# GRU, latent attention and ternary FFN on eight cores: rounding pass's DMAs on SyncE, loads in small pieces, fp16 products in the last two tiles, another order of steps

## The chip, the cores and the metric

One Trainium2 chip, one program on its 8 cores, no traffic between them. Core `c` works on batch element `c // 2`; both cores of a pair compute the whole recurrence and attention of their element, and each writes one half of its tokens. The metric is the device time of the slowest core, in microseconds (us).

## What is computed

The reference, cut to its parts (`x` is 4 x 512 x 512):

```python
# _L0_cond_ref: a GRU over 512 tokens, hidden size 512, start state cond
r = sigmoid(i_r + h_r); z = sigmoid(i_z + h_z); n = tanh(i_n + r * h_n)
h_new = (1.0 - z) * n + z * h
# _L0_attn_ref: latent attention, 16 heads; ranks 384 (q) and 128 (kv), 64 rotary columns, causal
q = rmsnorm(x @ w_q_a) @ w_q_b;  c_kv, k_pe = split(x @ w_kv_a)
p = softmax(mask(q . k * scale));  out = (p @ v) @ w_out
# _L0_cond2_ref: block sums of 64 tokens, scored against a query, mixed back, layernorm
# _L0_ffn_ref: ternary weights, then silu(x @ W_up.T) * (x @ W_gate.T) @ W_down.T
scale = mean(|w|) + eps;  q = clip(round(w / scale), -1, 1) * scale
x = x + attn(gru(cond, x));  x = x + ffn(mix(x, cond))
```

## The kernel before

It is written engine by engine: each engine has its own program in fixed order, and semaphores join them. The work has four stages.

**Start.** SyncE (SP) loads the first 128 columns of `x_t`, the recurrent weights (`w_hh`, four pieces) and the input weights (`w_ih`, four pieces) and four small constants (L330 to L341). ScalarE (ACT) and VectorE (DVE) split `w_hh` into a high and a low fp16 part; TensorE (PE) computes the gate inputs of the first 128 tokens (L691).

**Recurrence.** 512 steps, `step(t)` on each engine. On PE a step is 16 matmuls with the low part of the state (L427), 16 with the high part (L434) and 64 small ones for the n gate (L442, L445). DVE transposes (L999, L1000, L1002), reduces (L993) and ends the step with two scans (`TENSOR_TENSOR_SCAN`, L1013 and L1015) that write the new state. In front of `step(t)` on PE, and behind it on DVE and ACT, `between(t)` issues what other work is due at step t. Where PE has nothing due, it runs four matmuls whose result nobody uses (`stay_warm`, L625).

**Background.** What `between` issues is set by tables. Gate inputs of later tokens at steps 2 to 73; folding of the attention weights at steps 76 to 123; then the attention. The tokens are cut in 7 tiles: tokens 0 to 127, and six of 64 tokens. When a tile's tokens have come out of the recurrence, `latent_at(t)` issues its latents on the steps r = 1 to 11 behind it: `latent_q` (L465) in three parts, two of them at r = 1; `latent_kv` (L477); `square_sums` (L493, L495), `spread_rms` (L503) and so on. Then its units follow, 8 for a tile of 64 tokens (two heads each, one every 6 steps) and 16 for the first tile (one head each, every 3 steps). A unit's parts stand at the offsets of `PHASES`: `project_rope` (L538), `project` (L552), `scores_latent` (L567, fp32), `scores_rope` (L577, fp32), row maximum, exponential, normalising, `turn_probs` (transposes, L588), `values` (L600, fp32), `output` (L615).

**Rounding pass.** GpSimd (POOL) loads the FFN weights in 48 pieces of 256 KB twice: once for the sum of absolute values (L805 on ACT, from step 2 on, every second step), and once for rounding (`ternary`, L1124 and L1136 on DVE, 97 half-steps at steps 104 to 354). `store_ternary` on POOL waits for a rounded piece, stores it (L1285) and loads the next but one (L1279). The reciprocal roots of the norm (`roots`, L1292) stand in the same queue.

**End.** Behind step 511 come the latents of the last tile and its 8 units, one projection ahead of the scores, while SP loads the rounded weights into the place of the recurrence's weights. Then the mixing (L1375 to L1416) and the FFN of the core's own 256 tokens (L1428, L1436).

The lines that hold the order are few: `FIRST_UNIT` says how long behind its last token a tile's first unit starts, `PHASES` at what offset each part stands, `AT_END` what is late in a tile's last units.

Of the kernel before, what the change touches and what calls it, by code (L numbers as in the profile page):

```python
# [14 lines left out]
P = 128  # L15
# [37 lines left out]
FIRST_UNIT = 12  # L53
# [3 lines left out]
          HALF_P: dict(project_rope=1, project=2, copy_q=2, rotate=1, scores_latent=4, scores_rope=5, row_max=5,  # L57
                       exponent=6, normalise=6, turn_probs=8, copy_probs=8, values=12, copy_o=12, output=15)}
AT_END = {P: {}, HALF_P: {2: dict(output=14), 1: dict(values=14, copy_o=14, output=17)}}
WARM = 4  # L60
WARM_LATENTS = (14, 6)
# [19 lines left out]
def background():  # L81
# [3 lines left out]
    for g, (q, _) in enumerate(UNITS[:FIRST[-1]]):  # L85
        pace = TILES[q][1]
        if g == FIRST[q]:
            at = max(at, sum(TILES[q]) + FIRST_UNIT)
        before_last = q == len(TILES) - 2
        phases = {**PHASES[pace], **({} if before_last else AT_END[pace].get(FIRST[q + 1] - g, {}))}  # L90
# [54 lines left out]
def recurrence_and_attention(nc, a, tern_scratch, sem, sb, bank, ident, ones, minus_half, x1_t, block_parts, w_scale, late,  # L145
# [10 lines left out]
    in_bias = sb("in_bias", [P, GC])  # L156
    state_bias = sb("state_bias", [P, GC])
    h0 = sb("h0", [P, C])
# [64 lines left out]
    q_rot = sb("q_rot", [P, 2, P])  # L223
    negmax = sb("negmax", [P, 2])
# [4 lines left out]

    def score_bank(g):  # L230
# [4 lines left out]
    ld_wih = [sem(f"ld_wih{c}") for c in range(C)]  # L235
    ld_x = [sem("ld_x_first"), sem("ld_x_rest")]
# [4 lines left out]
    ld_fold = [sem("ld_fold0"), sem("ld_fold1")]  # L241
    ld_raw = [sem("ld_raw0"), sem("ld_raw1")]
    cleared, filled = sem("cleared"), sem("filled")
    w_split = [sem("w_split_high"), sem("w_split_rest"), sem("w_split_low")]
    bias_step = sem("bias_step")
    gi_mm, gi_kept, gi_first = sem("gi_mm"), sem("gi_kept"), sem("gi_first")
# [10 lines left out]

    rz_mm = sem("rz_mm")
# [21 lines left out]
    ABS_STEP = 2  # L280
    MIX_STEP, MIX_PACE = 33, 4
    LATENTS = 12
# [7 lines left out]
    def latent_at(t):  # L290

        for r in range(1, LATENTS):
            if t - r in START:
                return START[t - r], r
        return None, None
# [3 lines left out]
    def vector_has_work(t):  # L299

        if any(name in ("copy_o", "normalise", "row_max", "rotate", "add_attention", "sum_blocks")
               for name, _ in parts_at.get(t, ())):
# [4 lines left out]
        return latent_at(t)[1] in (2, 3, 6, 7, 9, 10)  # L307

    TERN_AT = [t for t in range(LIMIT_STEP + 2, T) if not vector_has_work(t)][:2 * NPIECE + 1]
    assert len(TERN_AT) == 2 * NPIECE + 1  # L310
    tern_at = {t: j for j, t in enumerate(TERN_AT)}

    def pieces_before(t):

        return sum(TERN_AT[2 * i + 2] < t for i in range(NPIECE))


# [6 lines left out]
    N_CONST = 4  # L324
    N_ATT = 8
    with nc.Block() as block:
        @block.sync
        def _(sp):
# [11 lines left out]
            for dst, src in ((ident, "ident"), (in_bias, "in_bias"), (state_bias, "state_bias"), (h0, "h0")):  # L340
                sp.dma_start(dst[:], a[src]).then_inc(ld_const, 16)  # L341
# [9 lines left out]
            sp.dma_start(kva_raw, a["w_kva"]).then_inc(ld_lat_w[1], 16)  # L351
            for dst, src in ((rope, "rope"), (rope_q, "rope_q"), (dup, "dup"),
                             (ident_bf, "ident_bf"), (causal, "causal"), (ln_q, "ln_q"), (ln_kv, "ln_kv"),
                             (x1_t, "x_t")):
                sp.dma_start(dst[:], a[src]).then_inc(ld_att, 16)
            for i in range(2 * C):
                if i > 0:
                    sp.wait_ge(mix_out, 2 * i)
                sp.dma_start(mix_in, a[("wk_t", "wo_t")[i // C]][:, i % C]).then_inc(ld_mix, 16)
            for head in range(NH):  # L360
# [1312 lines left out]
```

## Time and profile before

| | us |
|---|---|
| median of 3 runs | 1565.01 (1559.45 to 1575.55) |
| the profiled execution, its own time | 1564.23 |
| its span, slowest core (core 3) | 1562.7 |
| its spans, all cores | 1551.6 to 1562.7 |
| stage on core 3: start, up to the first scan | 35.0 |
| recurrence, first scan to last scan | 35.0 to 1443.1 |
| last tile, mixing and FFN | 1443.1 to 1562.7 |

| engine | busy us | share of the span |
|---|---|---|
| PE matmul | 1474.9 | 94% |
| PE weight loads | 1150.3 | 74% |
| DVE | 1061.0 | 68% |
| ACT | 758.3 | 49% |
| POOL | 85.4 | 5% |

A busy PE is not a PE at its peak: in the recurrence its matmuls are small and overlap, and the stages wait on one another in turn. The time of a run is the device time, 1.5 us over the profile's span. The granted TensorE clock is given per stretch as a share of full speed: 1.00 is 2.4 GHz, 0.50 is 1.2 GHz.

### The profile page before, as it was taken

How to read it: one execution, taken by the hardware profiler on the slowest of the kernel's cores; microseconds unless marked ns; L12 is line 12 of the kernel's file. 1: busy time of each engine (PE TensorE's matmuls, PEld its weight loads, DVE VectorE, ACT ScalarE, POOL GpSimd, SP SyncE). 2: the span in 40 equal slices, each digit the busy share in tenths (PEclk: the TensorE clock that was granted, in tenths of full speed). 3: DMA queues.
4: the chain of work that ended last, by engine and by line, in shares of the span. 5: the costliest groups of instructions: out<-in, count | busy, mean ns of one | idle time of the engine just before them, and what ended most of it. 6: DMA issues, size and time to landing. Idle time of an engine off the chain costs nothing. (4 is left out here: it accounts for less than half of the span.)

```text
span 1562.7 us, 88965 instructions; the slowest of 8 cores (1551.6 to 1562.7 us)
## 1 busy us (share of the span) xinstructions
PE 1474.9 (94%) x38599; PEld 1150.3 (74%) x38599; DVE 1061.0 (68%) x5542; ACT 758.3 (49%) x4211; POOL 85.4 (5%) x159
## 2 busy tenths in 40 slices
PE   5999999999999999999999999999999999999998
PEld 4677777676778877777777777777777776777777
DVE  3466656778777767777777877776667666666543
ACT  4466666655445544444444444444444444444322
POOL 0000010000100000101110110000000000000000
PEclk9699999999999999999999999999999999999989
DMA  8112233422100001111111111000000000000400
GB/s 283 49 57 65 75 95 106 136 76 68 44 14 4 4 7 31 44 45 41 37 39 39 38 51 34 31 4 4 4 4 4 4 4 4 4 4 10 157 1 14
DMA packets 20935, 67.80 MB, mean 43 GB/s; under 512 B 4928, under 2 KB 7744, under 8 KB 20032
## 3 DMA queue, kind: packets, MB, share of 16 engines
q0 software_dynamic: 9984, 31.47, 6.7%
q1 hardware_dynamic: 10560, 30.65, 6.2%
q8 instruction: 302, 4.95, 1.3%
q14 instruction: 89, 0.73, 0.2%
HBM read 55.29 MB, written 6.82 MB: 40 GB/s over the span
## 5 line engine op out<-in xcount | busy, mean ns | idle before, releaser
L442 PEld LDWEIGHTS bank<-h_parts,late 128*128 128x128 f16 x8192 | 433.6, 96 | 117.2 <-issue 108.0
L442 PE MATMUL bank<-h_parts,late 128*128 128x2 f16 x8192 | 478.7, 165 | 0.4
L445 PE MATMUL bank<-h_parts,late 128*128 128x4 f16 x8192 | 472.1, 165 | 1.3 <-issue 1.3
L445 PEld LDWEIGHTS bank<-h_parts,late 128*128 128x128 f16 x8192 | 439.0, 96 | 1.4 <-issue 1.4
L774 ACT ACTIVATE n_coef<-pre 128x4 f32<-128x4 f32 x512 | 107.4, 210 | 556.7 <-DVE pre L993 556.7
L427 PE MATMUL bank<-late,h_parts 128*2 128x256 f16 x8192 | 316.1, 273 | 58.7 <-DVE h_parts L1013 51.9
L999 DVE STREAM_TRANSPOSE turn<-bank 128x128 f32<-128x128 f32 x512 | 161.9, 316 | 231.2 <-PE bank L434 227.0
L434 PE MATMUL bank<-late,h_parts 128*2 128x256 f16 x8192 | 317.8, 274 | 0.0
L427 PEld LDWEIGHTS bank<-late,h_parts 128*2 128x2 f16 x8192 | 150.5, 81 | 195.7 <-DVE h_parts L1013 168.2
L434 PEld LDWEIGHTS bank<-late,h_parts 128*2 128x2 f16 x8192 | 195.6, 84 | 32.5 <-DVE h_parts L1018 0.5
L1013 DVE TENSOR_TENSOR_SCAN h_parts<-h_coef,bank 128x32 f16<-128x32 f32 x512 | 112.7, 220 | 127.8 <-ACT bank L778 127.8
L993 DVE TENSOR_REDUCE pre<-turn 128x4 f32<-128x12 f32 x1024 | 160.2, 156 | 18.9
L776 ACT ACTIVATE h_coef<-pre 128x4 f32<-128x4 f32 x512 | 107.3, 210 | 75.0
L787 ACT ACTIVATE bank<-h_full 128x8 f32<-128x8 f32 x511 | 90.9, 178 | 66.5 <-DVE h_full L1015 61.8
L1002 DVE STREAM_TRANSPOSE turn<-bank 128x64 f32<-128x64 f32 x512 | 122.7, 240 | 0.0
L791 ACT ACTIVATE hist<-h_parts 128x8 f16<-128x8 f16 x512 | 120.3, 235 | 0.7 <-DVE h_parts L1018 0.7
L1007 DVE TENSOR_TENSOR_SCAN n_sum<-n_coef,bank 128x24 f32<-128x24 f32 x512 | 104.3, 204 | 4.8 <-PE bank L445 2.2
L1000 DVE STREAM_TRANSPOSE turn<-bank 128x64 f32<-128x64 f32 x512 | 105.9, 207 | 0.0
L800 ACT ACTIVATE turn<-late 128x8 f32<-128x8 f32 x512 | 103.2, 202 | 0.0
L1018 DVE TENSOR_TENSOR h_parts<-h_full,h_parts 128x4 f16<-128x4 f32 x512 | 91.0, 178 | 17.5
L1015 DVE TENSOR_TENSOR_SCAN h_full<-h_coef,bank 128x32 f32<-128x32 f32 x512 | 99.4, 194 | 0.2
L778 ACT ACTIVATE bank<-n_sum 128x8 f32<-128x8 f32 x512 | 93.2, 182 | 2.9 <-DVE n_sum L1007 2.1
(180 smaller groups left out, 1731.0 us busy)
## 6 DMA issues: line engine op xcount, KB each, us to landing
raw<-in_ffn POOLq DMA_DIRECT2D x96, 256.0 KB, 3.3
fold_in<-in_fold SPq DMA_DIRECT2D x16, 576.0 KB, 3.9
late<-tern_scratch SPq DMA_DIRECT2D x3, 2048.0 KB, 16.7
wqk_mem<-in_w_hh SPq DMA_DIRECT2D x4, 768.0 KB, 12.3
wvo_mem<-in_w_ih SPq DMA_DIRECT2D x4, 768.0 KB, 16.2
tern_scratch<-abs_out POOLq DMA_DIRECT2D x24, 128.0 KB, 2.4
tern_scratch<-tern_piece POOLq DMA_DIRECT2D x24, 128.0 KB, 2.2
w_rope_in<-in_w_rope SPq DMA_DIRECT2D x8, 192.0 KB, 4.5
```

Source lines behind the costliest of these rows:

```text
L427: pe.matmul(rz_bank[32 * j:32 * j + 2, 0:2 * P], h_parts[:, c, 6:8], w_low[:, c, j * 2 * P:j * 2 * P + 2 * P], start=(c == 0), stop=False, ...
L434: mm = pe.matmul(rz_bank[32 * j:32 * j + 2, 0:2 * P], h_parts[:, c, 4:6], w_high[:, c, j * 2 * P:j * 2 * P + 2 * P], start=False, stop=(c ...
L442: pe.matmul(n_terms[:, m, 1:5:2], w_low[:, c, RZ + m * P:RZ + m * P + P], h_parts[:, c, 6:7].to_broadcast([P, 2]), start=(m == 0 and c == ...
L445: mm = pe.matmul(n_terms[:, m, 1:5].rearrange("p (i s) -> p i s", i=2), w_high[:, c, RZ + m * P:RZ + m * P + P], h_parts[:, c, 4:6].unsque ...
L774: act.activation(n_coef[:, :, 3], pre[:, 0], ACT.Tanh, scale=0.5 / UP).then_inc(r_and_s, 1)
L776: act.activation(h_coef[:, :, 2], pre[:, 1], ACT.Tanh, scale=-0.5 / UP).then_inc(z_gate, 1)
L791: act.activation(hist[:, :, :, t].rearrange("p s c -> p c s"), h_parts[:, :, 4:6], ACT.Copy).then_inc(h_kept, 1)
L993: dve.tensor_reduce(pre[:, i], turn_sums[i], AX_X, ALU.add).then_inc(signal, 1)
L999: dve.transpose(turn[:, 0, :, 1:33], rz_bank[:, 0:P]).then_inc(turned, 1)
L1000: dve.transpose(turn[:, 1, 0:C // 2, 1:33], rz_bank[:, P:P + HALF_P]).then_inc(turned, 1)
L1002: dve.transpose(turn[:, 1, C // 2:, 1:33], rz_bank[:, P + HALF_P:2 * P]).then_inc(turned, 1)
L1013: dve.tensor_tensor_scan(flat(h_parts[:]), flat(h_coef[:]), n_bank[:, 8 * C:16 * C], 0.0, ALU.mult, ALU.add).then_inc(h_done, 1)
```

## The change

Five things, in order of the program.

1. **Loads.** The three constants that the start needs come as one tensor `first`; `ident` comes later. The last piece of `w_ih` comes as three, one per gate, and PE waits for each where it uses it. The rest of `x_t` comes by tiles of 128 columns, `w_qa`, `w_kva` and what the attention needs in pieces, each held back by a wait on the step counter `h_kept`. The first two pieces for the absolute sums are held back as well, and that pass starts at step 8 in place of 2. DVE keeps the n gate of the first tile in two parts (16 columns, then 112).
2. **Rounding pass.** The second loads and the stores are issued by SP. Its half-steps now stand at steps 126 to 441, spread out.
3. **Latents.** Their steps come from a table `LATENT`, one part a step for the first tile, whose first unit starts one step later. `square_sums` is cut in two.
4. **Units.** In tiles of 64 tokens `project` and `copy_q` move from offset 2 to offset 1, where `project_rope` stands.
5. **The last two tiles** (`SPLIT`, tokens 384 to 511) use three fp16 products (high x high, high x low, low x high) for `scores_latent` and `values` in place of one fp32 product. The keys, queries and probabilities are split for it: ACT writes the high part while it copies, and DVE subtracts to get the low part (`low_q`, `low_probs`, `low_new_keys` and others). Behind step 511 the projections run two units ahead of the scores.

The core of the diff:

```diff
-FIRST_UNIT = 12
+FIRST_UNIT = {P: 13, HALF_P: 12}
+LATENT = {P: dict(q=(1, 2, 3), kv=(4, 5), keep_q=3, keep_kv=5, squares=(4, 6), keys=7, sums=(7, 8), mean=8, diagonal=9,
+                  spread=11, scale=11, parts=12, rows=13),
...
-          HALF_P: dict(project_rope=1, project=2, copy_q=2, rotate=1, scores_latent=4, scores_rope=5, row_max=5,
+          HALF_P: dict(project_rope=1, project=1, copy_q=1, rotate=1, scores_latent=4, scores_rope=5, row_max=5,
                       exponent=6, normalise=6, turn_probs=8, copy_probs=8, values=12, copy_o=12, output=15)}
+SPLIT_PHASES = dict(low_q=2, low_probs=9)
+SPLIT = len(TILES) - 2
...
-            for dst, src in ((ident, "ident"), (in_bias, "in_bias"), (state_bias, "state_bias"), (h0, "h0")):
-                sp.dma_start(dst[:], a[src]).then_inc(ld_const, 16)
...
-            load_wih(3)
-            sp.dma_start(x_t[:, :, P:], a["x_t"][:, :, P:]).then_inc(ld_x[1], 16)
-            sp.dma_start(qa_raw, a["w_qa"]).then_inc(ld_lat_w[0], 16)
+            sp.dma_start(first_mem[:], a["first"]).then_inc(ld_const, 16)
+            for g in range(GATES):
+                cols = slice(g * D, g * D + D)
+                sp.dma_start(w_ih[:, C - 1, cols], a["w_ih"][:, C - 1, cols]).then_inc(ld_wih_last[g], 16)
...
+            sp.wait_ge(abs_done, NPIECE)
+            for i in range(2):
+                load_again(i)
+            for i in range(NPIECE):
+                w, n = divmod(i, NPIECE // 3)
+                sp.wait_ge(tern_done, 2 * i + 2)
+                sp.dma_start(tern_scratch[w, :, n * TW:n * TW + TW], tern_piece[i % 2]).then_inc(tern_stored, 16)
+                if i + 2 < NPIECE:
+                    load_again(i + 2)
...
+            def low_probs(g):
...
+                dve.wait_ge(pt_done, g + 1)
+                chunks = key_chunks(UNITS[g][0])
+                whole, (k, rows) = sum(rows == P for _, rows in chunks) * P, chunks[-1]
+                low = dve.tensor_tensor(split_prob[:, g % 2, 1, 0:whole], turned_bank(g)[:, 0:whole],
+                                        split_prob[:, g % 2, 0, 0:whole], ALU.subtract)
```

On PE, one unit in the recurrence in the second last tile. `L427` is the start of a step of the recurrence; what stands ahead of it is the background work of that step. Before:

```order
L600 MATMUL bank<-fold_in,x_t 128x128 x4
L427 MATMUL bank<-late,h_parts 2x256 x16
...
L538 MATMUL bank<-parts_mem,w_rope 128x64 x9
L625 MATMUL bank<-late 1x256 x4
L427 MATMUL bank<-late,h_parts 2x256 x16
...
L588 MATMUL bank<-ident,fold_in 128x128 x3
L588 MATMUL bank<-ident,fold_in 64x128
L552 MATMUL bank<-parts_mem,wqk_mem 128x64 x18
L427 MATMUL bank<-late,h_parts 2x256 x16
```

Now (the step starts with `L503`):

```order
L712 MATMUL bank<-fold_in,raw 128x128 x12
L503 MATMUL bank<-late,h_parts 2x256 x16
...
L620 MATMUL bank<-parts_mem,w_rope 128x64 x9
L638 MATMUL bank<-parts_mem,wqk_mem 128x64 x18
L503 MATMUL bank<-late,h_parts 2x256 x16
...
L693 MATMUL bank<-ident,fold_in 128x128 x3
L693 MATMUL bank<-ident,fold_in 64x128
L743 MATMUL bank<-late 1x256 x4
L503 MATMUL bank<-late,h_parts 2x256 x16
```

The values became 12 fp16 matmuls in place of 4 fp32 ones (a trace shows each fp32 one as two), and the projection moved from the step of the transposes to the step of the rotary projection; `stay_warm` changed places with it.

On PE behind the last step, up to the first scores of the last tile. Before (`L600` values, `L465` and `L477` latents, `L567` scores):

```order
L600 MATMUL bank<-fold_in,x_t 128x128 x4
L465 MATMUL bank<-hist,w_qa 128x64 x36
L477 MATMUL bank<-hist,w_kva 128x64 x24
L615 MATMUL bank<-parts_mem,wvo_mem 128x64 x24
...
L538 MATMUL bank<-parts_mem,w_rope 128x64 x9
L552 MATMUL bank<-parts_mem,wqk_mem 128x64 x18
L567 MATMUL bank<-x_t,q_t 128x512
```

Now:

```order
L543 MATMUL bank<-hist,w_qa 128x64 x36
L712 MATMUL bank<-fold_in,raw 128x128 x12
L555 MATMUL bank<-hist,w_kva 128x64 x24
...
L733 MATMUL bank<-parts_mem,wvo_mem 128x64 x24
...
L620 MATMUL bank<-parts_mem,w_rope 128x64 x9
L638 MATMUL bank<-parts_mem,wqk_mem 128x64 x36
L620 MATMUL bank<-parts_mem,w_rope 128x64 x9
L660 MATMUL bank<-raw,q_t 128x512 x3
```

The values of the second last tile moved behind the first latents, and two units are projected ahead of the first scores. On DVE the same stretch now holds, between the query's low part and the first row maximum:

```order
L1255 TENSOR_TENSOR raw<-x_t,raw 128x64
L1262 TENSOR_TENSOR raw<-bank,raw 128x128
L1236 TENSOR_TENSOR q_rot<-bank,rope_q 64x64 x4
L1268 SCALAR_TENSOR_TENSOR q_t<-bank,q_t 128x128
L1236 TENSOR_TENSOR q_rot<-bank,rope_q 64x64 x4
L1268 SCALAR_TENSOR_TENSOR q_t<-bank,q_t 128x128
L1314 SCALAR_TENSOR_TENSOR x_t<-bank,x_t 128x4x64
L1294 TENSOR_REDUCE negmax<-bank 128x1
```

of which the two `raw` rows, the two `q_t` rows and one of the two `q_rot` rows were not there before.

## Rows read from the trace of the kernel before

**Rows 1.** All cores: span and mean granted clock.
```profile
core 3: 1562.7 us, clock 0.986
core 6: 1551.6 us, clock 0.997
```

**Rows 2.** The scan that ends a step (L1013): its starts, and how many in two stretches.
```profile
L1013 DVE TENSOR_TENSOR_SCAN h_parts<-h_coef,bank x512: 219/220/222, 35.0 to 1443.1; 128x32 f16<-128x32 f32 x171
...
35.00:78.20 43.20, 2.86 (x13) 0.72 0.25 70
86.80:130.00 43.20, 3.53 (x16) 1.00 0.18 52
```

**Rows 3.** Timeline of the start: start us, us, engine, line, count, idle before.
```profile
26.63 5.62 PE L691 MATMUL bank<-x_t,wvo_mem 128*128 128x128 f32 x48 [1.69 <-DMA wvo_mem<-in_w_ih]
```

**Rows 4.** DMA issues up to 36 us: size of one, median us to landing.
```profile
raw<-in_ffn POOLq DMA_DIRECT2D x2, 256.0 KB, 9.3
```

**Rows 5.** One stretch of the start: busy time of five engines, clock, DMA share, GB/s.
```profile
24.00:28.00 4.00, 2.31 (x17) 2.01 (x17) 1.76 (x1) 3.55 (x3) 0.00 (x0) 0.82 0.92 303
```

**Rows 6.** Timeline of the first tile's latents, steps 128 to 134.
```profile
389.89 1.50 PE L465 MATMUL bank<-hist,w_qa 128*128 128x128 f16 x24
390.66 0.19 DVE L1015 TENSOR_TENSOR_SCAN h_full<-h_coef,bank 128x32 f32<-128x32 f32 x1
...
396.35 0.83 PE L477 MATMUL bank<-hist,w_kva 128*128 128x128 f16 x12
...
397.11 0.19 DVE L1015 TENSOR_TENSOR_SCAN h_full<-h_coef,bank 128x32 f32<-128x32 f32 x1
399.81 0.19 DVE L1015 TENSOR_TENSOR_SCAN h_full<-h_coef,bank 128x32 f32<-128x32 f32 x1
...
408.40 0.19 DVE L1015 TENSOR_TENSOR_SCAN h_full<-h_coef,bank 128x32 f32<-128x32 f32 x1
```

**Rows 7.** Timeline of two projections of the first tile, ahead of one step.
```profile
456.79 0.66 PE L538 MATMUL bank<-parts_mem,w_rope 128*128 128x128 f16 x9
457.29 0.67 PE L552 MATMUL bank<-parts_mem,wqk_mem 128*128 128x128 f16 x9
...
457.62 0.19 DVE L1015 TENSOR_TENSOR_SCAN h_full<-h_coef,bank 128x32 f32<-128x32 f32 x1
...
460.44 0.19 DVE L1015 TENSOR_TENSOR_SCAN h_full<-h_coef,bank 128x32 f32<-128x32 f32 x1
```

**Rows 8.** Timeline of one unit of the second last tile, about step 472.
```profile
1330.03 1.33 PE L600 MATMUL bank<-fold_in,x_t 128*128 128x128 f32 x8
1330.79 0.19 DVE L1015 TENSOR_TENSOR_SCAN h_full<-h_coef,bank 128x32 f32<-128x32 f32 x1
...
1336.57 0.19 DVE L1015 TENSOR_TENSOR_SCAN h_full<-h_coef,bank 128x32 f32<-128x32 f32 x1
...
1339.48 0.19 DVE L1015 TENSOR_TENSOR_SCAN h_full<-h_coef,bank 128x32 f32<-128x32 f32 x1
```

**Rows 9.** Timeline of the last tile: one unit on PE, and the end of the last.
```profile
1464.40 1.10 PE L567 MATMUL bank<-x_t,q_t 128*128 128x512 f32 x2
...
1465.37 1.10 PE L577 MATMUL bank<-x_t,q_rot 128*128 128x512 f32 x2
...
1466.31 1.05 PE L600 MATMUL bank<-fold_in,x_t 128*128 128x128 f32 x8
...
1467.20 0.42 PE L538 MATMUL bank<-parts_mem,w_rope 128*128 128x64 f16 x9
...
1469.16 1.10 PE L567 MATMUL bank<-x_t,q_t 128*128 128x512 f32 x2
...
1492.90 0.42 DVE L1111 SCALAR_TENSOR_TENSOR x_t<-bank,x_t 128x256 f32<-128x256 f32 x1 [0.97 <-PE bank L615]
```

**Rows 10.** The chain that ended last, in the FFN: start, us, what.
```profile
1519.88 1.75 PE bank L1428 x16
```

**Rows 11.** The FFN pieces (`raw`): their loads, 96 in all, from issue to landing.
```profile
DMA to landing us min/median/max: 2.8/3.3/10.2
```

More of the change, by code:

```diff
@@ L234, in recurrence_and_attention @@
     ld_whh = [sem(f"ld_whh{c}") for c in range(C)]
-    ld_wih = [sem(f"ld_wih{c}") for c in range(C)]
-    ld_x = [sem("ld_x_first"), sem("ld_x_rest")]
+    ld_wih = [sem(f"ld_wih{c}") for c in range(C - 1)]
+    ld_wih_last = [sem(f"ld_wih_last_{gate}") for gate in ("r", "z", "n")]
+    ld_x = [sem(f"ld_x{tile}") for tile in range(NT)]
     ld_const = sem("ld_const")
@@ L290, in latent_at @@
     def latent_at(t):
[L292 to L295, printed above, removed]
+        for end, q in START.items():
+            phases = LATENT[TILES[q][1]]
+            if end < t <= end + phases["rows"]:
+                return q, t - end, phases
+        return None, None, None
     parts_at = background()
     def vector_has_work(t):
-        if any(name in ("copy_o", "normalise", "row_max", "rotate", "add_attention", "sum_blocks")
+        if any(name in ("low_q", "low_probs", "copy_o", "normalise", "row_max", "rotate", "add_attention", "sum_blocks")
                for name, _ in parts_at.get(t, ())):
@@ L388, in gate_input @@
                 tile, m = divmod(i, GC)
+                if part == 0 and m == 0:
+                    pe.wait_ge(ld_x[tile], 16)
+                if part == 0 and i == GC:
+                    pe.wait_ge(gi_rest, 1)
                 if part == 0 and i >= GC + 2:
@@ L566, in scores_latent @@
                     pe.wait_ge(exp_done, g)
+                if q >= SPLIT:
+                    for n, (w, part) in enumerate(PRODUCTS):
+                        pe.matmul(score_bank(g)[:, 0:end], split_q[:, g % 2, w], split_kv[:, part, 0:end],
+                                  start=(n == 0), stop=False, skip_group_check=True)
+                    return
                 pe.matmul(score_bank(g)[:, 0:end], q_t[:, g % 2], kv_t[:, 0:end], start=True, stop=False,
@@ L598, in values @@
                 chunks = key_chunks(q)
+                if q >= SPLIT:
+                    for k, rows in chunks:
+                        if g == NU - 1 and k == NT // 2:
+                            pe.wait_ge(probs_low, g - SPLIT_UNIT + 2)
+                        for n, (w, part) in enumerate(PRODUCTS):
+                            mm = pe.matmul(o_bank[:, 0:P], split_rows[0:rows, w, k, :],
+                                           split_prob[0:rows, g % 2, part, k * P:k * P + P], start=(k == 0 and n == 0),
+                                           stop=(k == len(chunks) - 1 and n == 2))
+                    mm.then_inc(pv_mm, 1)
+                    return
                 for k, rows in chunks:
@@ L679, in _ @@
             for end in START:
-                busy.update(range(end + 1, end + 4))
+                phases = LATENT[TILES[START[end]][1]]
+                busy.update(range(end + 1, end + phases["kv"][1] + 1))
+                busy.update(end + r for r in (*phases["sums"], phases["spread"]))
             pe.wait_ge(cleared, 1)
@@ L713, in _ @@
             pe.wait_ge(turned, 3 * T)
-            values(FIRST[-1] - 1)
             for m in range(QC):
                 latent_q(last, m)
+            values(FIRST[-1] - 1)
             for i in range(2):
                 latent_kv(last, i)
+            spread_keys(last)
+            for half in range(2):
+                square_sums(last, half)
             output(FIRST[-1] - 1)
-            spread_keys(last)
-            square_sums(last)
             warm(WARM_LATENTS[0])
@@ L1218, in _ @@
             fill.then_inc(cleared, 1)
-            split_rest(0)
+            for c in range(C):
+                split_rest(c)
             dve.wait_ge(ld_const, 16 * N_CONST)
```

437 lines of the change are left out of this document (293 added, 144 removed).

## The prediction

> **What bounds the kernel now.** I read the granted clock of all cores first, then the starts of the scan that ends each step, then the timelines of the start, of single steps and of the last tile, and last the issues and landings of the transfers.
>
> The slowest core is core 3 with 1562.7 us; the fastest, core 6, needs 1551.6 [rows 1]. On core 3 the first scan is at 35.0 and the last at 1443.1 [rows 2], so 511 steps take 1408.1. Undisturbed at full clock, 16 steps take 43.2, or 2.70 a step [rows 2]. At that pace the recurrence would take 1379.7. The excess, 28.4, is the most that tables of background work could win. About 8.1 of it lie in one early stretch: at mean clock 0.72, part of it at the half level, 43.2 us hold 13 scans, three fewer [rows 2]. Nothing the kernel did there differs from what it does around it but the work of the first steps. The other 20 are background work on PE in front of steps. Each core thus has three serial parts, 35.0 of start, 1408.1 of steps and 119.6 behind them, and I price the change in each.
>
> **Start.** The first scan waits for PE, which runs 48 fp32 matmuls from 26.63, 5.62 long, behind the third piece of `w_ih` [rows 3]. The DMA engines are 0.92 busy in that stretch at 303 GB/s [rows 5], so bytes ahead of that piece cost time. The two FFN pieces of 256 KB (0.52 MB) that POOL asks for early [rows 4] now wait for the second and fifth state, and 0.07 MB of `ident` go later: 0.59 MB / 303 GB/s = 1.9. I take -1.9. Least is nothing (these bytes may have filled gaps), most -3.5, if the later loads that now wait (`w_qa` and the rest of `x_t`) also shared bandwidth. Three small pieces in place of the last one of 0.79 MB: full engines hide the cost of three issues, and PE is busy for 5.62 with work on hand, so 0. The n gate kept in 16 columns first saves nothing that I count, since PE still leads. Bound of the other side: a lone 256 KB piece lands in 2.8 at best [rows 11]; three one after another would be 8.4 where 0.79 MB at 303 GB/s take 2.6, so +5.8.
>
> The Trainium skill speaks against small pieces: its page "DMA: Bandwidth & Descriptors", section "Bandwidth", advises batches of at least 1 MiB, and its section on the anatomy of one DMA gives a fixed cost of about 2.0 us each. By it two more pieces would be an estimated +4. The rows show engines 0.92 busy with many transfers queued [rows 5], where a fixed cost can lie under the others.
>
> **Rounding pass on SP.** It takes from POOL 48 loads and 48 stores, and POOL keeps the roots. On SP they stand behind the constants and ahead only of the final weight loads, which wait for the last step anyway. POOL's roots were never what a step waited for, and DVE never waited for a rounding load, whose median landing is 3.3 and worst 10.2 [rows 11], with half-steps mostly six steps, 16 us, apart for a piece. So 0, with the rival below for a loss. The half-steps end at step 441, ahead of the end, so the weights' last loads don't move.
>
> **Latents of the first tile.** 24 matmuls ahead of a step (1.50 for 24 and 0.83 for 12, so 0.056 each and 1.34 together) lengthen it: from 390.66 to 397.11 two steps take 6.45, +1.05, while 12 take 2.70, +0 [rows 6]. Square sums in one step: 8.59 for three steps, +0.49 [rows 6]. One part a step leaves each at 12: -1.05 - 0.49 = -1.5. Least 0, if the parts' copies move into steps that are full too.
>
> **Projections moved beside the rotary ones** (40 units). 27 matmuls of 64 columns: half of 0.056 each, 0.8 in all. The first tile puts 18 of 128 columns in front of a step, about 1.1 of PE, and that step takes 2.82, +0.12 [rows 7]. Less work costs no more: 0 to +0.12, and I take 0, as the 12 matmuls of [rows 6]; at +0.1 in 40 units it would be +4. What it frees are the steps with transposes and 18 projections: in the second last tile 2.91, +0.21 [rows 8]. Seven units there give -1.5 at most; rotate and the query's low part on DVE in the new step take back some 0.5. So -1.0. In the four tiles before it, with fewer transposes, 32 units: between 0 and -0.21 each; I take 0.02, -0.6, near the lower end, as one tile's seven full steps are the only ones with a clear excess.
>
> **fp16 values in the second last tile.** Eight passes of fp32 cost the two steps behind them 5.78, +0.38 [rows 8]. Now it is 12 fp16 matmuls, 0.67, which cost 0 in [rows 6]. Seven units: -2.6. The scores become 3 passes for 4 in steps that showed little excess; unit 0 and the rest -0.5. The subtractions on DVE (`low_q` 128x128, `low_probs` 128 x up to 448) are new; the trace has none of them. From below 0, as `rotate` beside a step costs next to nothing; from above 0.2 a unit, the excess of the transposes' step. I take +0.02 x 16 = +0.3. Sum of this and of the 0.2 for keys split: about -2.6.
>
> Recurrence: -1.5 - 1.0 - 0.6 - 2.6 = -5.7, from +1.5 (projections at +0.1, nothing from the earlier tiles, half of the rest) to -7.5 (each term at its upper end).
>
> **Last tile.** A unit's period is 4.76 (1464.40 to 1469.16); its latent scores take 0.97 (to 1465.37), its values 0.89 (1466.31 to 1467.20) [rows 9]. fp16, 16 matmuls of 256 columns take 1.75 [rows 10], so 0.109 each, 0.22 for 512 columns, 0.65 for three. A unit loses 0.97 - 0.65 = 0.32 and 0.89 - 0.67 = 0.22: -0.54, period 4.22. DVE per unit then has some 3.5 of work (rotate, maximum, normalising, copy and two subtractions), still under 4.22, but `low_probs` now stands between `turn_probs` and `values`, so the first value waits about 1.2 more; two projections ahead give the second scores about that much back. The values of the second last tile move behind the first latents: +0.5. So five of the eight units gain fully: -2.7, +0.5, and the drain, whose last values are 0.2 shorter, -0.2: -2.4. Bounds: -4.5 (8 x 0.54) and +0.5 (DVE takes over as the bound). Counted from the last scan the last tile then ends 2.4 earlier than the 1492.90 of [rows 9]. Mixing and FFN are untouched.
>
> **Sum.** -1.9 - 5.7 - 2.4 = -10.0 on the execution's own 1564.23, so 1554.2. That execution lies 0.8 under the median of the runs, 0.05%, so I forecast 1554.
>
> **Rivals.**
> *The low clock stretch goes, too.* Its three steps lost, 8.1 [rows 2], are in core 3 and hardly in core 6, 11.1 apart [rows 1]. Start and first steps have other work on PE and DVE now; if the slowest core is rid of it, 1554 - 8 = 1546. For: core 6 shows that the program can run without. Against: the time is of the slowest of eight cores, and nothing in the change adds work to PE there.
> *The fp16 gain is eaten.* `low_probs` and `low_q` make DVE and ACT the chain: the 2.6 of the second last tile and the 2.4 of the last are gone, and half of the projections' +4 comes: 1554 + 5 + 2 = 1561. For: DVE is within 0.7 of the period. Against: it runs beside PE.
> *Small pieces land in series.* Each of the three pieces at the end of the start comes alone, +5.8: 1560. For it stands that PE uses each as it comes and that nothing urgent is queued behind; against it the busy engines of [rows 5]. It is also what the page's rule above amounts to.
> *SP becomes the queue that a step waits for (slower).* On SP a load stands behind a store that waits for DVE, and in four places the half-steps of one piece are only two steps, 5.4, apart, in one three, 8.1. Where a landing takes the worst 10.2 [rows 11], DVE stalls 10.2 - 5.4 = 4.8 and 10.2 - 8.1 = 2.1, and with it every engine; most pieces (28) have six steps, 16.2, and stay clear. 4 x 4.8 + 2.1 = 21; and 1554 + 21 = 1575; if the store adds a landing of 3.3 ahead of each load, 5 x 3.3 more, 1591. It decides from a landing of 5.4; the median, 3.3, is below.
> The change might also do nothing that shows: copies, not PE, set the excess of [rows 6, 8]; then 1562, counted with the eaten gain.
>
> **How the numbers follow.** Forecast 0.60; low stretch gone 0.21; gain eaten 0.10; pieces in series 0.04; SP's queue 0.05. A measurement of this kernel can tell about 1% from no change: faster is under 1549.4, slower over 1580.7. Faster: 0.21 and 0.02 of the forecast's own lower end, 0.23. Slower: the worse half of SP's case, and the unforeseen, 0.04. The rest, 0.73, is within 1%. The range takes the 1546 case and its edge, 1545, and the eaten gain, 1562.
>
> **What would show it.** Right: the first scan about 1.9 earlier; steps 129 to 134 at 2.70; the steps behind values and transposes of the second last tile under 2.80; the projections' steps at 2.70; last tile's period near 4.2 and its end 2.4 nearer to the last scan; no DVE wait for a rounding load. Wrong: a first scan at 35 or later; projection steps at 2.82 (+4); the last tile's period at 4.7 with PE waiting for `low_probs`; the stretch of [rows 2] with 16 scans on core 3 (1546); DVE waiting for `raw` between steps 126 and 441 (over 1575).

## The result, and the profile after

The changed kernel takes 1553.8 us (median of 8 runs, 1550.9 to 1576.7), the kernel before 1564.5 (8 runs, 1557.8 to 1587.1); the ratio is 0.994, with an interval of 0.992 to 0.996. The profiled execution has an own time of 1553.11 for the 1564.23 of before. The forecast was 1554. The number came out, but not by the forecast's own sum: two steps missed by several us each, in opposite directions, as follows. In some executions the cores of one die, or of both, have a granted clock of 0.94 to 0.98 and take longer; ratios are taken without the slowest of these, and where a profile has such a die, I read the cores of the other.

All cores, span and mean granted clock. The slowest is now core 2; the others lie 5 to 7 us below it.

```profile
core 2: 1551.1 us, clock 0.988
core 3: 1544.0 us, clock 0.993
```

The scan that ends a step (now L1166) on core 2, and the scans in the first 43.2 us from its first start:

```profile
L1166 DVE TENSOR_TENSOR_SCAN h_parts<-h_coef,bank x512: 220/220/222, 33.7 to 1431.5; 128x32 f16<-128x32 f32 x171
...
33.73:76.93 43.20, 3.52 (x16) 1.00 0.25 71
```

Sixteen scans stand where core 3 of before had 13 [rows 2]; no core of this profile has the half level in the first 20 steps. The three stages of the slowest core are 33.7, 1397.8 (33.7 to 1431.5) and 119.6; before they were 35.0, 1408.1 and 119.6. So the last stage, where I had forecast -2.4, gave nothing, and the recurrence gave 10.3 where I had -5.7. Within the last stage the last tile went from 50.2 to 52.6, and mixing and FFN, which I had called untouched, from 69.3 to 67.0: their work is the same, but the mean clock in them is 0.94 for 0.89.

To separate the work from the clock I take each step's gap on every core, keep the shortest of the eight, subtract 2.70 and sum: this is the excess at full clock.

| excess at full clock, us | before | after |
|---|---|---|
| steps 0 to 124 | 1.4 | 1.1 |
| latents of the first tile, 125 to 138 | 1.7 | 0.2 |
| the tiles up to step 445 | 10.5 | 9.9 |
| second last tile, 446 on | 5.7 | 1.7 |
| all | 19.2 | 12.9 |

That is -6.4. It looks near the -5.7 of the sum; the first experiment shows that 1.7 of it has another source. The rest of the 10.3 is clock: on core 3 of before the excess was 28.3, on core 2 now it is 18.1. The latents of the first tile and a unit of the second last tile, both on core 3 (start us, us, engine, line):

```profile
380.11 0.20 DVE L1168 TENSOR_TENSOR_SCAN h_full<-h_coef,bank 128x32 f32<-128x32 f32 x1
382.05 0.83 PE L543 MATMUL bank<-hist,w_qa 128*128 128x128 f16 x12
382.81 0.20 DVE L1168 TENSOR_TENSOR_SCAN h_full<-h_coef,bank 128x32 f32<-128x32 f32 x1
...
1316.28 0.93 PE L712 MATMUL bank<-fold_in,raw 128*128 128x128 f16 x12
1317.28 0.20 DVE L1168 TENSOR_TENSOR_SCAN h_full<-h_coef,bank 128x32 f32<-128x32 f32 x1
...
1319.48 0.69 PE L638 MATMUL bank<-parts_mem,wqk_mem 128*128 128x64 f16 x18
...
1319.98 0.20 DVE L1168 TENSOR_TENSOR_SCAN h_full<-h_coef,bank 128x32 f32<-128x32 f32 x1
...
1321.92 0.63 PE L693 MATMUL bank<-ident,fold_in 128*128 128x128 f32 x4
1322.48 0.60 PE L743 MATMUL bank<-late 128*1 128x256 f16 x4
...
1322.70 0.20 DVE L1168 TENSOR_TENSOR_SCAN h_full<-h_coef,bank 128x32 f32<-128x32 f32 x1
1325.52 0.19 DVE L1168 TENSOR_TENSOR_SCAN h_full<-h_coef,bank 128x32 f32<-128x32 f32 x1
```

Twelve latent matmuls in a step cost nothing (380.11 to 382.81 is 2.70, where two steps of 24 took 6.45 [rows 6]). The step behind the values (L712) takes 2.70 for 3.05. The step behind the joined projections (L638, with L620 ahead of it) takes 2.72, from 1319.98 to 1322.70, so they cost next to nothing. The step behind the transposes (L693) takes 2.82, from 1322.70 to 1325.52, for 2.91 before [rows 8]: over the 2.80 that I had named. The projections left it, but unused matmuls (L743) took their place.

What the forecast doesn't have stands at the ends of tiles. On core 2, from step 135 on (step t runs from scan t - 1 to scan t, counted from 0):

```profile
396.78 0.51 PE L572 MATMUL bank<-ones,lat_sq 128*128 128x1 f32 x4
397.49 0.19 DVE L1168 TENSOR_TENSOR_SCAN h_full<-h_coef,bank 128x32 f32<-128x32 f32 x1
399.42 0.39 PE L572 MATMUL bank<-ones,lat_sq 128*128 128x1 f32 x2
400.19 0.19 DVE L1168 TENSOR_TENSOR_SCAN h_full<-h_coef,bank 128x32 f32<-128x32 f32 x1
403.08 1.01 PE L743 MATMUL bank<-late 128*1 128x256 f16 x4
403.77 0.19 DVE L1168 TENSOR_TENSOR_SCAN h_full<-h_coef,bank 128x32 f32<-128x32 f32 x1
407.36 0.20 DVE L1168 TENSOR_TENSOR_SCAN h_full<-h_coef,bank 128x32 f32<-128x32 f32 x1
```

The same in stretches: length, then busy time of PE, weight loads, DVE, ACT and POOL, the granted clock, the DMA share, GB/s.

```profile
396.20:399.60 3.40, 3.06 (x89) 2.67 (x85) 1.97 (x14) 1.59 (x9) 0.00 (x0) 1.00 0.02 7
399.60:403.00 3.40, 3.32 (x68) 2.36 (x67) 2.07 (x11) 1.34 (x8) 0.00 (x0) 0.50 0.00 0
```

In front of two steps stand the small matmuls of the square sums, four passes of one column each time (L572, and in the second step L575 too), and in the first step two passes of 128 columns (L591). Then the clock goes to 0.50 and two steps take 3.58 and 3.59. The unused matmuls (L743) come back only at 403.08. In the diff, a line adds the steps of the square sums and of `spread_rms` to `busy`, the set of steps in which `stay_warm` isn't issued; the list of the change ahead leaves this out, as it does that 8 unused matmuls for 14 now stand behind the last tile's square sums. In this profile six of eight cores have such a stretch between steps 125 and 511: five of them at steps 135 or 136, others at 199, 202, 263, 327, 391, 394 or 455, all 8 to 11 steps behind a tile's last token (one more is at step 152). The kernel before has none there on any core (one, on core 0, at step 86).

The last tile on core 0, at full clock, and its end (L1314):

```profile
1457.82 0.81 PE L660 MATMUL bank<-raw,q_t 128*128 128x512 f16 x3
...
1462.06 0.81 PE L660 MATMUL bank<-raw,q_t 128*128 128x512 f16 x3
...
1479.66 0.42 DVE L1314 SCALAR_TENSOR_TENSOR x_t<-bank,x_t 128x256 f32<-128x256 f32 x1 [0.97 <-PE bank L733]
```

The period is 4.24, forecast 4.22, before 4.76 [rows 9]. From core 0's last scan (1432.2) the tile takes 47.9; before it took 49.9 on the other cores and 50.2 on core 3. On core 2 it takes 52.6:

```profile
1432.48 1.21 PE L543 MATMUL bank<-hist,w_qa 128*128 128x64 f16 x36 [1.46 <-issue]
1433.53 1.29 PE L712 MATMUL bank<-fold_in,raw 128*128 128x128 f16 x12
...
1483.68 0.42 DVE L1314 SCALAR_TENSOR_TENSOR x_t<-bank,x_t 128x256 f32<-128x256 f32 x1 [0.97 <-PE bank L733]
```

```profile
1433.90:1447.60 13.70, 13.20 (x142) 10.09 (x140) 4.53 (x21) 2.46 (x9) 0.69 (x1) 0.50 1.00 352
```

Behind the last step PE idles 1.46 us, since the values that used to stand there moved behind the latents, and from 1433.90 the clock is at half for 13.7 us. Five of eight cores have a half-clock stretch that begins 0.5 to 2.4 us behind the last scan, 3.4 long on four of them, where before none had one.

The loads of the rounding pass, on core 2, from issue to landing, both passes together [rows 11]:

```profile
DMA to landing us min/median/max: 2.6/3.1/5.1
```

### The profile page after: what moved, and what is told of

It reads as the page before. It is cut to its first block and busy times, and to the rows that moved or that the text cites. A ratio compares the mean times of both kernels' runs of the same rounds, so it can differ in the third digit from the quotient of the medians.

```text
span 1551.1 us, 89108 instructions; the slowest of 8 cores (1544.0 to 1551.1 us)
## 1 busy us (share of the span) xinstructions
PE 1458.8 (94%) x38613; PEld 1133.7 (73%) x38613; DVE 1077.8 (69%) x5590; ACT 759.0 (49%) x4216; POOL 33.6 (2%) x63
## 5 line engine op out<-in xcount | busy, mean ns | idle before, releaser
L503 PE MATMUL bank<-late,h_parts 128*2 128x256 f16 x8192 | 314.0, 272 | 64.4 <-DVE h_parts L1166 56.6
L503 PEld LDWEIGHTS bank<-late,h_parts 128*2 128x2 f16 x8192 | 149.0, 81 | 199.0 <-DVE h_parts L1166 170.1
L1166 DVE TENSOR_TENSOR_SCAN h_parts<-h_coef,bank 128x32 f16<-128x32 f32 x512 | 112.8, 220 | 127.5 <-ACT bank L896 127.5
L1168 DVE TENSOR_TENSOR_SCAN h_full<-h_coef,bank 128x32 f32<-128x32 f32 x512 | 99.7, 195 | 0.5
```

The source lines that it names most:

```text
L503: pe.matmul(rz_bank[32 * j:32 * j + 2, 0:2 * P], h_parts[:, c, 6:8], w_low[:, c, j * 2 * P:j * 2 * P + 2 * P], start=(c == 0), stop=False, ...
L1166: dve.tensor_tensor_scan(flat(h_parts[:]), flat(h_coef[:]), n_bank[:, 8 * C:16 * C], 0.0, ALU.mult, ALU.add).then_inc(h_done, 1)
```

## The experiments

Theory A: the half-clock stretches come from the places where the change leaves PE without its filler: the steps taken out of `stay_warm`, and the idle PE behind the last step. Theory B: they are chance, or come of latents spread thin. The changed kernel was run again beside three variants; all four share 19 runs of the kernel before.

**The changed kernel again.**

> The changed kernel once more, beside the next three on the same chip. Theory A (half-clock stretches behind the last token of a tile come from the steps in which stay_warm is left out): the same places again, granted clock 0.50 for 3 to 17 us at steps 134 to 138 on about half of the cores and at steps 199, 202, 327, 391, 394, 455 on some, and in the last tile 0.5 to 2.3 us behind the last scan. Theory B (chance): other places than those. Time 1551 to 1556 by both.

Measured: 1554.2 (median of 13), ratio 0.9955 (0.9925 to 0.9986). All eight cores have half-clock stretches between steps 125 and 511, at steps 135, 136, 202, 327, 330, 391, 394 and 455 (two at 152), none longer than 13.7; three cores have one of 13.7 us 2.0 to 2.4 us behind the last scan. The places repeat; which core gets one does not. The repetition speaks for A.

**Filler in the steps of the sums.**

```diff
             for end in START:
                 phases = LATENT[TILES[START[end]][1]]
                 busy.update(range(end + 1, end + phases["kv"][1] + 1))
-                busy.update(end + r for r in (*phases["sums"], phases["spread"]))
```

> The four unused matmuls (stay_warm) stand again in the steps of square_sums and spread_rms of every tile, as in the kernel before. Theory A: no stretch at half clock between step 125 and step 511 on any core, excess over 2.70 us a step behind step 125 about 12 us on every core (now 12.3 to 17.8), time 2 to 4 us less than the changed kernel. Theory B (the latents are spread too thin, whatever stands beside them, or chance): half-clock stretches stay, time the same within 1 us. At full clock the four matmuls cost nothing by both, or up to 0.2 us in each of some 20 steps if PE is full there.

Measured: 1551.4 (6 runs), ratio 0.9947 (0.9930 to 0.9964). No core has a half-clock stretch between steps 125 and 511. The same steps on core 2:

```profile
396.17 0.50 PE L572 MATMUL bank<-ones,lat_sq 128*128 128x1 f32 x4
396.61 0.60 PE L743 MATMUL bank<-late 128*1 128x256 f16 x4
396.88 0.19 DVE L1167 TENSOR_TENSOR_SCAN h_full<-h_coef,bank 128x32 f32<-128x32 f32 x1
399.60 0.19 DVE L1167 TENSOR_TENSOR_SCAN h_full<-h_coef,bank 128x32 f32<-128x32 f32 x1
402.33 0.19 DVE L1167 TENSOR_TENSOR_SCAN h_full<-h_coef,bank 128x32 f32<-128x32 f32 x1
```

The excess behind step 125 is 13.9 to 14.4 on every core (12.3 to 17.8 before the edit). A is right on the cause; the cost was not nothing: in the tiles of 64 tokens, at full clock, the step of the sums takes 2.85 and that of `spread_rms` 2.88, for 2.70 without filler, so the filler gives back 1.7 of the up to 5.5 that it saves. B falls: the latents are as thin as in the changed kernel.

This 1.7 bears on the forecast too, for the kernel before had the filler in these steps and paid for it. The square sums of the second last tile, on core 3 of before (L1015, L625) and of the changed kernel (L1168), 2.84 and 2.69 from scan to scan:

```profile
1280.92 0.49 PE L625 MATMUL bank<-late 128*1 128x256 f16 x3
1281.06 0.19 DVE L1015 TENSOR_TENSOR_SCAN h_full<-h_coef,bank 128x32 f32<-128x32 f32 x1
1283.90 0.19 DVE L1015 TENSOR_TENSOR_SCAN h_full<-h_coef,bank 128x32 f32<-128x32 f32 x1
...
1268.13 0.20 DVE L1168 TENSOR_TENSOR_SCAN h_full<-h_coef,bank 128x32 f32<-128x32 f32 x1
1270.82 0.19 DVE L1168 TENSOR_TENSOR_SCAN h_full<-h_coef,bank 128x32 f32<-128x32 f32 x1
```

With the filler put back, the sum of the shortest gaps is 14.5 for 19.2 of before and 12.9 of the changed kernel. So of the -6.4, -1.7 come from the filler that was left out, and -4.7 from everything that the forecast had priced.

**Filler behind the last step.**

```diff
             pe.wait_ge(turned, 3 * T)
+            warm(8)
             for m in range(QC):
                 latent_q(last, m)
```

> Eight unused matmuls (0.9 us) behind the last step, ahead of the last tile's latents, where PE now idles 1.6 us. Theory A: the half-clock stretch that begins 0.5 to 2.3 us behind the last scan is gone on all cores; last scan to the end of the last tile 47.9 us on each (now 47.9 to 52.6), time 1 to 3 us less. Rival: the stretch has its cause in the values and latents that follow or in the 2 MB loads beside them, and stays; or PE isn't ready when the last state is, and the first latents come up to 0.9 us later on every core.

Measured: 1550.6 (7 runs), ratio 0.9939 (0.9926 to 0.9952). The last tile takes 47.9 on all eight cores, for 47.9 to 52.6 in both profiles without this filler. On core 0 the filler ends before the state is there:

```profile
1431.19 1.03 PE L743 MATMUL bank<-wqk_mem 128*1 128x256 f16 x8
1432.68 1.22 PE L543 MATMUL bank<-hist,w_qa 128*128 128x64 f16 x36 [0.45 <-ACT hist L910]
```

Latents, values and the 2 MB loads beside them are the same, so the stretch was due to the idle PE ahead of them.

**Both.** The edit is the sum of the two.

> Both of the last two. Theory A: slowest core near 1544 to 1546 us in its span, time 1546 to 1549, 3 to 7 us less than the changed kernel, ratio to the kernel before about 0.990. Theory B: no different from the changed kernel.

Measured: 1548.6 (8 runs), 5.6 less than the changed kernel's median on the same chip; ratio 0.9939 (0.9919 to 0.9959). The intervals of the four overlap, so by times alone the order is likely, not shown; the clock rows are what is clear. One core has one stretch of 3.4 us between steps 125 and 511 (at step 152). The ratio was expected at 0.990; in part it is higher because the kernel before was faster on this chip, 1560.6.

**Projections back at offset 2.**

```diff
-          HALF_P: dict(project_rope=1, project=1, copy_q=1, rotate=1, scores_latent=4, scores_rope=5, row_max=5,
+          HALF_P: dict(project_rope=1, project=2, copy_q=2, rotate=1, scores_latent=4, scores_rope=5, row_max=5,
...
-SPLIT_PHASES = dict(low_q=2, low_probs=9)
+SPLIT_PHASES = dict(low_q=3, low_probs=9)
```

> Changed kernel with project and copy_q of the 64-token tiles back at offset 2 (low_q at 3). The prediction's step (moving them to the rotary projection gains what the transposes' step loses, the joined step costs nothing): in the second last tile the step with 27 projections falls from 2.82 to 2.75 or less, the step with transposes and 18 projections rises from 2.70 to 2.91, in all 0.1 to 0.2 a unit worse, 1 us in that tile, 0 to 0.6 in the earlier ones. Rival (it is only moved from one step to the other): sum over the recurrence the same within 0.3.

Measured: 1586 (one run). In tiles 3 and 4 (steps 318 to 445) the excess is 4.05 for 3.54: +0.5, as forecast (0.6). In the second last tile the step behind transposes and projections is 2.91 for the 2.82 of the transposes with filler, 0.6 in seven units where the forecast had 1.0. The step behind the rotary projections is 2.71 with the others or without them: the expectation had taken the 2.82 for this step. But my edit brought a new wait, and the tile's excess went from 1.7 to 19.1. On core 2:

```profile
1336.37 0.22 DVE L1166 TENSOR_TENSOR_SCAN h_parts<-h_coef,bank 128x32 f16<-128x32 f32 x1 [0.25 <-ACT bank L896]
...
1337.48 0.27 DVE L1268 SCALAR_TENSOR_TENSOR q_t<-bank,q_t 128x128 f16<-128x128 f32 x1
1337.81 1.29 PE L660 MATMUL bank<-raw,q_t 128*128 128x448 f16 x3 [1.93 <-DVE q_t L1268]
...
1342.31 0.22 DVE L1166 TENSOR_TENSOR_SCAN h_parts<-h_coef,bank 128x32 f16<-128x32 f32 x1 [0.25 <-ACT bank L896]
```

DVE issues `low_q` behind step 3 of the unit, PE needs it ahead of step 4: it waits 1.93, the step starts late, and the clock falls (0.72 over 6.0 us), so one step takes 5.94 (from 1336.37). So the time prices the wait and not the move; the move is read from the steps beside it.

**First FFN pieces at once.**

```diff
                 if i < 2:
-
-                    pool.wait_ge(h_kept, 3 * i + 2)
+                    pass
```

> Changed kernel in which POOL issues its first two FFN pieces (0.52 MB) at once, as before. If bytes ahead of the input weights are what the start lost, the first scan comes 1.7 us later, mean over the cores 35.3 (changed kernel 33.8, e0 33.3). If the held-back loads of SP made the gain, it stays at 33.3 to 33.8. The first steps may again show a long half-clock stretch if these loads were its cause; by chance not more than in one core of eight.

Measured (one run, 1558.5): first scan at 36.0, mean of eight cores (35.2 to 37.4). The other variants and the changed kernel have means of 33.2 to 34.1. So these 0.52 MB cost about 2.4 (1.9 to 2.8), forecast 1.7 for them. No core has a stretch at half clock in the first 20 steps here either; one has 17.1 us at step 28, a place where others have 3 to 10.

**Last weights in one load.**

```diff
-            for g in range(GATES):
-                cols = slice(g * D, g * D + D)
-                sp.dma_start(w_ih[:, C - 1, cols], a["w_ih"][:, C - 1, cols]).then_inc(ld_wih_last[g], 16)
+            sp.dma_start(w_ih[:, C - 1], a["w_ih"][:, C - 1]).then_inc(ld_wih_last[0], 16)
```

> Changed kernel with the last piece of w_ih as one load of 768 KB again. My step (pieces cost nothing and save little): first scan the same to 1 us later, mean over cores 33.5 to 34.8, since PE then starts all 48 matmuls behind one landing. Rival of the prediction (small pieces cost a fixed time each): first scan 2 us or more earlier, 31.5.

Measured (one run, 1552.7): first scan at 33.7, mean of the cores, among the 33.2 to 34.1 of the others. Within that scatter the three pieces give and cost nothing. PE on core 3 of the changed kernel shows why: from the second of the four parts of `w_ih` on it runs without a wait (72 passes, three parts; on core 2 it waits 1.01 us for the third part, and not for the last).

```profile
19.38 11.05 PE L814 MATMUL bank<-x_t,wvo_mem 128*128 128x128 f32 x72 [3.19 <-DMA wvo_mem<-in_w_ih]
```

The forecast had weighed the Trainium skill, "DMA: Bandwidth & Descriptors": its section "Bandwidth" advises batches, and its section "Anatomy of one DMA — SWDGE (gpsimd) path" has a fixed cost of about 2.0 us for a load that GpSimd issues. By it, as an estimate, this variant would have won some 4 us. These loads are issued by SP, and here a fixed cost of two more doesn't show.

**Rounding pass on GpSimd.** The second loads and stores go back to POOL, in its old order around the roots, at the new steps.

> Changed kernel with the rounding pass's second loads and stores issued by GpSimd again, at the same steps. My step (the move costs and gains nothing): every step between 126 and 511 within 0.02 us of the changed kernel at full clock, time 1551 to 1556. Rival (SyncE's issue is what lets the last tiles run): single steps near the roots of a tile or DVE's half-steps longer by 1 us and more.

Measured: 1553.3 (6 runs), ratio 0.9954 (0.9929 to 0.9979); the excess at full clock is 12.85 for 12.88 of the changed kernel. Which engine issues these loads and stores is worth nothing either way. The half-steps on DVE kept their new steps in this variant, so what their new places cost was not tried.

**Values in fp32.** In `values`, one fp32 product on `kv_rows` and `prob_t` stands in place of the three; `low_probs` is an empty operation.

> Changed kernel with values in fp32 again in the last two tiles; DVE's subtraction for the probabilities is left out, scores stay in fp16 products, and the last rows' low part is computed from other data. Prediction's term: the step behind values in the second last tile goes from 2.70 back to about 3.05, +0.35 in each of 7 units, +2.4 us; in the last tile 0.89 for 0.67 on PE, period 4.24 to 4.46. Rival (the order of the parts made the gain): step at 2.70, period at 4.24.

```profile
1319.00 1.33 PE L712 MATMUL bank<-fold_in,x_t 128*128 128x128 f32 x8
1319.63 0.22 DVE L1165 TENSOR_TENSOR_SCAN h_parts<-h_coef,bank 128x32 f16<-128x32 f32 x1 [0.25 <-ACT bank L895]
...
1322.68 0.22 DVE L1165 TENSOR_TENSOR_SCAN h_parts<-h_coef,bank 128x32 f16<-128x32 f32 x1 [0.25 <-ACT bank L895]
```

Measured (one run, 1567.7; the mean clock is 0.97 to 0.98 on cores 0 to 3, so I read cores 4 to 7): on core 4 the step behind the values is 3.05 again; the second last tile's excess is 4.20 for 1.70, +2.5 (forecast 2.6 less 0.1 for the low part). The last tile's period is 4.47 for 4.24, and the tile takes 49.5 to 49.6 on these four cores, +1.6.

**No low part of the probabilities.** An empty operation stands for the subtraction, and the third product takes the high part once more.

> Changed kernel without DVE's low part of the probabilities (an empty operation stands in its place; the third product takes the high part). If the subtractions run beside PE, as forecast, recurrence the same within 0.3 us and the last tile's period stays at 4.24; only the first value comes some 0.5 to 1 us earlier, so the last tile takes 47 to 47.5 for 47.9. If DVE is the bound of a unit, the period falls under 4.1 and the last tile takes 46.

The mean clock is 0.95 to 0.96 on cores 0 to 3, so the time of 1582 says nothing, and cores 4 to 7 are read. Core 6:

```profile
1456.00 0.81 PE L661 MATMUL bank<-raw,q_t 128*128 128x512 f16 x3
1460.24 0.81 PE L661 MATMUL bank<-raw,q_t 128*128 128x512 f16 x3
```

The period stays at 4.24: PE bounds a unit, DVE doesn't. The tile takes 47.2, 0.7 less, about what was expected from the first value's wait. In the recurrence the second last tile's excess is 2.00 for 1.67 to 1.70. The rise sits in two single steps (491 takes 3.04 for 2.71, 501 takes 2.99 for 2.75, while 471 falls from 2.99 to 2.75), the others are the same within 0.05: the subtraction is free there, as forecast. Why single steps move stays open.

**First tile's latents dense again**, on top of the filler in the steps of the sums.

> The kernel with stay_warm in the sums' steps (e1) and the first tile's latents at the steps of the kernel before: 24 matmuls ahead of two steps, square sums in one. Prediction's term: two steps at 3.22 again and one about 0.5 longer, steps 125 to 139 together 1.3 to 1.6 us longer at full clock than in e1. Rival (it was the companions of these parts on ACT and DVE): no difference.

```profile
379.80 1.50 PE L543 MATMUL bank<-hist,w_qa 128*128 128x128 f16 x24
380.56 0.20 DVE L1167 TENSOR_TENSOR_SCAN h_full<-h_coef,bank 128x32 f32<-128x32 f32 x1
...
383.79 0.20 DVE L1167 TENSOR_TENSOR_SCAN h_full<-h_coef,bank 128x32 f32<-128x32 f32 x1
```

Measured (one run, 1555.7): the step is 3.23 again; steps 125 to 138 hold 1.95 for the 0.43 of the variant with filler: +1.5, the forecast's term. No core has a half-clock stretch between steps 125 and 511 here either.

**Two matmuls of filler, and more of it behind the last tile.** The filler behind the last step (`warm(8)`) stays.

```diff
+            short = set()
...
-                busy.update(end + r for r in (*phases["sums"], phases["spread"]))
+                short.update(end + r for r in (*phases["sums"], phases["spread"]))
...
-                    stay_warm(rz_bank[0:1, 2 * P:4 * P], w_high[:, 0, 0:2 * P], WARM)
+                    stay_warm(rz_bank[0:1, 2 * P:4 * P], w_high[:, 0, 0:2 * P], 2 if t in short else WARM)
...
-WARM_DRAIN = 8
+WARM_DRAIN = 16
```

> e12 with two unused matmuls in place of four in the steps of the square sums and of spread_rms, and 16 in place of 8 behind the last tile's last output, where PE waits 1.0 us for the mixing. Those steps took 0.15 to 0.18 longer with four (0.11 us each of PE work): with two they should take 2.70 again and the recurrence be 1.5 us shorter, excess behind step 125 about 12.3 on every core, if two are enough to keep the granted clock at 1.00. If they are not, half-clock stretches come back at steps 135 and 199 on some cores. Mixing and FFN: 65.5 to 67 on all cores if the 1.0 us of idle PE was what starts the half-clock stretch at 50 to 53 us behind the last scan, 67 to 69 as in e12 if not. Time 1546 to 1548.5.

Measured: 1549.3 (12 runs, 1546.1 to 1572.5) beside 1564.2 for the kernel before on that chip: ratio 0.9904 (0.9873 to 0.9935). The excess at full clock is back at 12.9, and the cost of the filler is gone. It doesn't hold the clock everywhere: cores 0 and 2 have one stretch of 3.4 us each (steps 199 and 391). Sixteen behind the last tile didn't help: mixing and FFN take 65.8 to 69.5, and all eight cores still go to half clock 4 to 14 us behind the tile's end. By its ratio to the kernel before this is the fastest version, by its median (1549.3 for 1548.6) it isn't; the two ran on different chips and their intervals overlap. Both lie clearly under the kernel before. Their medians are some 5 us under that of the changed kernel, which ran beside the two fillers together, with an overlapping interval, and not on this chip.

## Why the forecast came out, step by step

**Start: -1.9 forecast, -1.3 on the slowest cores, -3.2 in the mean of eight** (36.9 to 33.8). The mechanism, bytes ahead of the input weights, was right and its size low: the FFN pieces alone are worth about 2.4 by experiment. The small pieces at 0 were right.

**Rounding pass: 0.** For the issuing engine this is shown by its undoing. The rival in which SP's queue becomes what a step waits for did not come: the worst landing is 5.1, below the 5.4 from which it was to decide.

**Recurrence: -5.7 forecast, -6.4 at full clock, but -4.7 with the filler put back.** The forecast's terms against the sums of the shortest gaps, measured between the kernel before and the variant with filler in the steps of the sums:

| us | forecast | measured |
|---|---|---|
| steps 0 to 124 | 0 | -0.3 |
| latents of the first tile | -1.5 | -1.2 |
| the tiles up to step 445 | -0.6 | +0.5 |
| second last tile | -3.6 | -3.7 |
| all | -5.7 | -4.7 |
| filler left out | no term | -1.7 |

By undoing them, the latents are worth 1.5, the values 2.5 (forecast 2.6) and the moved projections 0.5 up to step 445 (0.6) and 0.6 in the second last tile (1.0). So these mechanisms hold, and "projection steps at 2.82", a sign of being wrong, did not come: they take 2.72. Missing from the forecast are losses of some 1.0 in the tiles up to step 445: step 194 takes 3.53 for 2.73, step 422 takes 3.13 for 2.82. Units of the first tile start one step later and the rounding pass's half-steps have new places; no run takes the two apart. "Steps 129 to 134 at 2.70" missed in one: step 134 takes 2.94, for 3.18, and the copies of the last latents (L1181, L1184) now stand on DVE in it.

**Last tile: -2.4 forecast, -2.0 at full clock** (47.9 for 49.9). The period was right; the start of the chain was under-priced. From the first to the last scores the tile is 3.5 shorter on core 0 (26.8 for 30.3), where the sum had 2.7; but the first scores come 11.1 behind the last scan, for 9.7, +1.4 where it had +0.5.

**The step that failed: no term for PE's filler.** The latents' step counts "One part a step leaves each at 12" and the last tile's "The values of the second last tile move behind the first latents: +0.5"; neither asks what keeps PE at work in the steps and in the gap that this leaves, with `stay_warm` taken out of the steps of the sums. On the slowest core this cost 4.7 in the last tile (52.6 for 47.9), and about 4.2 in the recurrence (excess behind step 125 of 16.5, for 12.3 on the two cores without a stretch), and it gave back 1.7 of work at full clock. The sum should have had about +9 and -1.7 here, and a forecast of about 1561 with everything else as it stood.

**The step that covered it: the early half-clock stretch was kept in the slowest core** (rival, 0.21). It was 8.1 in core 3 of before, and no core of the changed kernel or its variants has a stretch at 0.50 in steps 3 to 20. With it gone and the filler's terms in, the sum would be about 1553, where 1553.1 was measured. That is luck: two misses of 7 and 8 us cancel, and so do the smaller ones under them, among them the 2.3 that the clock gave in mixing and FFN.

The mean over eight cores isn't moved much by a single stretch: 1556.5 to 1546.4, -10.1. It meets the -10.0 of the sum by cancelling as well: start -3.2 (forecast -1.9), recurrence -4.7 (-5.7), last tile -0.7 (-2.4), mixing and FFN -1.4 (0).

Whether the change removed the early stretch or it is rare is not settled by traces: the variant with the early FFN pieces, the only cause I could name, had none either, and of before there is one profile. The spans speak for rare. The kernel before ran 46 times beside the experiments; in the 35 runs in which no core's mean clock is under 0.98 its slowest core takes 1559.7 in the mean, and only 6 of them reach the 1562 and more of the profiled execution. So the forecast started from an execution some 3 us slower than most.

## What to carry to other kernels

When a diff moves or drops filler matmuls, or leaves PE to wait where it had work, price the clock: list the steps that lose their filler, take from the trace what a step costs at the half level (3.59 for 2.70 here), and what the filler itself costs at full clock (1.7 in all here). Sum the steps' excess as the shortest of all cores, so that work and clock come apart; and check that a sum which hits the number also hits its terms. Filler isn't free where PE is near its slack: four matmuls cost 0.15 to 0.18 in those steps, two cost nothing and left two of eight cores with a short stretch.

## What the runs showed of the hardware

The granted clock went to 0.50 about the two steps that had eight passes of one column, two of 128 and no filler in front of them, though PE was busy 3.06 of the 3.40 us before, and behind 1.46 us of idle PE. In these places it stayed down for 3.4 to 17.1 us, with PE 3.32 of 3.40 us busy in one of them. The Trainium skill, "TensorE: Matmul & The Clock Gate", section "What's actually happening", has the slow level as the default that activity releases. The runs agree: without filler in those steps six of eight and eight of eight cores fell, with four unused matmuls in them none did at those steps. Which core falls differs from run to run. A late operand (1.93 us) at one place in each unit was followed by a fall of the clock at steps 464, 470, 476 and on, so that a wait of 2 us cost a step 3.2 (5.94 for 2.70). The 0.52 MB of FFN loads delayed the first scan by about 2.4 (one run, 1.9 to 2.8), more than the 1.7 that their bytes take at 303 GB/s.
